# Attention summed over the normalised rows before its weight matrix, column scores off TensorE, and a last batch that ends in two halves

### Which function is being tuned?

```python
# x: 4 x 512 token numbers; H = 64 features, E = 16 experts of F = 128, two chosen
h = einsum('btkh,ohk->bto', emb[clip(x + (-4..4))], W) + b     # 9-tap window of the embedding
z = layernorm(h);  p = z @ W_att                               # 64 x 64
e = leaky_relu((p @ a1)[:, :, None] + (p @ a2)[:, None, :], 0.01)
h = h + elu(softmax(e) @ p)
z = layernorm(h);  logits = z @ gate_w + gate_b
w = softmax(top2(logits))
moe = sum over the 2 chosen experts of w * (relu(z @ w1[e] + b1[e]) @ w2[e] + b2[e])
out = h + layernorm(z + moe) * gamma + beta
```

### What does the change do?

The attention is summed over the normalised rows and the weight matrix comes after: `zv` holds 63 features of z1 times the column weight, and the column weight itself (the 64th feature is minus the sum of the others). Four wide products (64 x 512) go to two halves of a bank, ScalarE copies them (`sums_t`), and four products with `att_w` give the rows and the denominator. The small products of `project` are gone: GpSimd multiplies z1 by a row (`sum_f2`) and VectorE reduces it. `keep_z2` places the normalised rows beside the gates before they are turned, so that `add_first_rows` adds b2 and the residual in one pair of products of 256 columns per half; `begin_down` is gone. Each batch has an output tile of its own. The last batch is copied and folded in two halves, into two banks, gamma is multiplied in before the deviation is known, and four operations write the output. The large weight loads wait for another gather, the w1 rotation is in two parts, and the lists of all engines are reordered.

```diff
@@ SyncE
-            sp.wait_ge(gathered[2][TILES - 1], 16)
+            sp.wait_ge(gathered[3][1], 16)
             sp.dma_start(rows_raw[:, :], rows_bc.to_broadcast([PARTS, 2 * H])).then_inc(bc_in, 16)
...
-                             y_out[b % 2][:, :, :].rearrange("p q h -> p (q h)")).then_inc(out_stored[b], 16)
+                             y_out[b][:, :, :].rearrange("p q h -> p (q h)")).then_inc(out_stored[b], 16)
@@ GpSimd
+            def sum_f2(b):
+                pool.wait_ge(wa_made, 1)
+                pool.wait_ge(z1_made, b + 1)
+                if b > 1:
+                    pool.wait_ge(f2_diff_made, b - 1)
+                pool.tensor_tensor(f2_prod[b % 2][:, :, :], z1[b % 2][:, :, 0, :], over_tiles(f2_row), ALU.mult).then_inc(f2_prod_made, 1)
+
+            def keep_z2(b):
+                pool.wait_ge(z2_made, b + 1)
...
+                pool.tensor_copy(gates[:, :, H:2 * H], z2[b % 2][:, :, 0, :]).then_inc(z2_kept, 1)
...
             gather(1, 2)
+            gather(1, 3)
             gather(2, 0)
-            gather(1, 3)
             gather(2, 1)
+            gather(2, 2)
             gather(2, 3)
-            gather(3, 1)
+            gather(3, 0)
             pool.wait_ge(const_made, 3)
             inverse_deviation(0, 0)
-            gather(2, 2)
-            gather(3, 0)
+            gather(3, 1)
             gather(3, 2)
+            sum_f2(0)
+            rotate_gate()
+            inverse_deviation(0, 1)
             gather(3, 3)
@@ ScalarE
+            def copy_sums(b):
+                act.wait_ge(sums_ps, b + 1)
+                act.activation(sums_t[:, :], bank_b[:, :], ACT.Copy).then_inc(sums_made, 1)
...
+            def empty_last_down():
+                act.wait_ge(down_ps, BATCHES * PAIRS)
+                act.wait_ge(fold_ps, BATCHES - 1)
+                for now in halves:
+                    act.activation(moe[:, now], down_bank[:, now], ACT.Copy).then_inc(moe_made, 1)
@@ TensorE
-                for q in range(TILES):
-                    last = nc.tensor.matmul(small_nh(b)[:, q, :], z[0:H, q * PARTS:(q + 1) * PARTS], wh, start=True, stop=True)
-                last.then_inc(h_ps, 1)
...
-                    for i in range(TILES):
-                        last = nc.tensor.matmul(att_ps[:, i, :], probs[:, j, i * PARTS:(i + 1) * PARTS], hv[b % 2][:, j, :],
...
+                    a = j % 2
+                    last = nc.tensor.matmul(bank_b[a * H:(a + 1) * H, :], zv[b % 2][:, j, :], probs[:, j, :], start=(j < 2), stop=(j >= 2))
+                last.then_inc(sums_ps, 1)
+
+            def weigh_sums(b):
+                pe.wait_ge(sums_made, b + 1)
+                for q in range(TILES):
+                    last = nc.tensor.matmul(att_ps[:, q, :], sums_t[:, q * PARTS:(q + 1) * PARTS], att_w[:, :], start=True, stop=True)
+                last.then_inc(att_done, 1)
...
-                nc.tensor.matmul(down_bank[0:H, :], unfold[:, :], z2_t[b % 2][0:H, :], start=True, stop=False)
-                nc.tensor.matmul(down_bank[H:2 * H, :], b2_rows[H:2 * H, :], gates_t[b % 2][H:2 * H, :], start=True, stop=False)
+            def add_first_rows(b):
+                for a in range(2):
+                    now = slice(a * SEQ // 2, (a + 1) * SEQ // 2)
+                    nc.tensor.matmul(down_bank[a * H:(a + 1) * H, now], first_w, gates_t[b % 2][:, now], start=False, stop=False)
...
+            def fold_last():
+                for a in range(2):
+                    pe.wait_ge(moe_made, BATCHES + a)
+                    for q in range(2 * a, 2 * a + 2):
+                        last = nc.tensor.matmul(folded_last[a][:, q - 2 * a, :], moe[:, q * PARTS:(q + 1) * PARTS], fold[:, :], start=True, stop=True)
+                    last.then_inc(fold_ps, 1)
@@ VectorE
+                dve.wait_ge(f2_prod_made, b + 1)
+                linked(nc.vector.tensor_reduce(f2_cols[:, :], f2_prod[n][:, :, :], axis=AX, op=ALU.add))
...
-                nc.vector.tensor_tensor(hv[n][:, :, 0:H], small_nh(b)[:, :, 0:H], hv[n][:, :, H:NH].to_broadcast([PARTS, TILES, H]),
-                                        ALU.mult).then_inc(hv_made, 1)
+                nc.vector.tensor_tensor(zv[n][:, :, 0:ONE], z1[n][:, :, 0, 0:ONE], zv[n][:, :, ONE:H].to_broadcast([PARTS, TILES, ONE]),
+                                        ALU.mult).then_inc(zv_made, 1)
...
+                linked(nc.vector.tensor_tensor(att[:, :, :], t["centred"][:, :, :], over_tiles(gamma_bc), ALU.mult))
+
+            def write_last_y():
...
+                for q in range(TILES):
+                    last = nc.vector.scalar_tensor_tensor(y_out[BATCHES - 1][:, q, :], att[:, q, :], t["rstd"][:, q:q + 1],
+                                                          h1_beta[BATCHES - 1][:, q, :], ALU.mult, ALU.add)
+                last.then_inc(out_made, 1)
...
             scores(0)
             make_probs(0)
-            rotate_weights()
-            finish_attention(0)
+            norm_h0(1)
             copy_windows(3, 1)
+            rotate_weights(0)
+            make_z1(1)
+            finish_attention(0)
             norm_h1(0)
-            norm_h0(1)
-            make_z2(0)
             norm_h0(2)
-            make_z1(1)
-            make_spread()
+            make_z2(0)
+            scores(1)
+            make_z1(2)
+            make_probs(1)
             dve.wait_ge(dve_chain, numbered)
             dve.wait_ge(gates_zero, 1)
             choose_experts(0)
             weigh_experts(0)
-            scores(1)
-            make_probs(1)
+            finish_attention(1)
```

More of the change, by code:

```diff
@@ L63, in tower @@
         taps = turned_raw[:, 2 + 2 * H:].rearrange("h (k o) -> h k o", k=TAPS)
[L64 to L67, removed]
+        a_rep = sb("a_rep", [H, 2 * PARTS])
+        gate_w = sb("gate_w", [H, E])
+        att_raw = sb("att_raw", [PARTS, 2 * H])
+        att_w = sb("att_w", [PARTS, NH])
+        wf = sb("wf", [PARTS, 2 * PARTS + H])
+        f2_row = wf[:, 2 * PARTS:]
+        f2_prod = [sb(f"f2_prod{n}", [PARTS, TILES, H]) for n in range(2)]
+        f2_cols = sb("f2_cols", [PARTS, TILES])
         rows_raw = sb("rows_raw", [PARTS, 2 * H])
@@ L89, in tower @@
         exp_r = sb("exp_r", [PARTS, TILES])
-        hv = [sb(f"hv{n}", [PARTS, TILES, H + 1]) for n in range(2)]
+        zv = [sb(f"zv{n}", [PARTS, TILES, H]) for n in range(2)]
+        sums_t = sb("sums_t", [PARTS, SEQ])
         probs = sb("probs", [PARTS, TILES, SEQ])
@@ L123, in tower @@
         y_gam = sb("y_gam", [PARTS, TILES, H])
-        y_out = [sb(f"y_out{n}", [PARTS, TILES, H]) for n in range(2)]
+        y_out = [sb(f"y_out{b}", [PARTS, TILES, H]) for b in range(BATCHES)]
         bank = [ctx.enter_context(nc.psum_tensor(f"bank{n}", [PARTS, 512], f32)) for n in range(8)]
@@ L133, in tower @@
         folded = bank_b[:, 0:TILES * H].rearrange("p (q h) -> p q h", q=TILES)
+        folded_last = [t[:, 0:2 * H].rearrange("p (q h) -> p q h", q=2) for t in (bank_b, bank_c)]
+        halves = [slice(a * SEQ // 2, (a + 1) * SEQ // 2) for a in range(2)]
         logits_psum = bank_c[:, 0:TILES * E].rearrange("p (q e) -> p q e", q=TILES)
@@ L444, in _ @@
             copy_windows(3, 2)
+            copy_last_rows(3)
+            save_h0(2)
             copy_windows(3, 3)
-            save_h0(2)
-            copy_last_rows(3)
+            copy_z1(1)
+            exps(1)
+            copy_convolution(3)
             copy_z2(0)
-            copy_z1(1)
             exp_gap(0)
-            copy_convolution(3)
+            copy_sums(1)
+            copy_gates(0)
+            exp_negative_part(1)
+            copy_z1(2)
             save_h0(3)
-            copy_gates(0)
-            exps(1)
+            copy_z2(1)
             hide(0, 0)
-            exp_negative_part(1)
             hide(0, 1)
+            exp_gap(1)
             hide(0, 2)
-            copy_z1(2)
             hide(0, 3)
[L461 to L465, removed]
             exps(2)
             copy_gates(1)
+            hide(0, 4)
+            copy_sums(2)
+            hide(0, 5)
+            hide(0, 6)
+            exp_negative_part(2)
             hide(0, 7)
-            exp_negative_part(2)
             empty_down(0)
@@ L615, in gate @@
                 for q in range(TILES):
-                    last = nc.tensor.matmul(logits_psum[:, q, :], z2_t[b % 2][0:H, q * PARTS:(q + 1) * PARTS], gate_w, start=True, stop=True)
+                    last = nc.tensor.matmul(logits_psum[:, q, :], z2_t[b % 2][0:H, q * PARTS:(q + 1) * PARTS], gate_w[:, :], start=True, stop=True)
                 last.then_inc(logits_ps, 1)
@@ L627, in spread_gates @@
                 for a in range(SPREAD):
-                    half = slice(a * H, (a + 1) * H)
-                    nc.tensor.matmul(spread_banks[a][:, :], spread[half, a, :], gates_t[0][half, :], start=True, stop=True).then_inc(spread_ps, 1)
+                    rows = slice(a * QUARTER, (a + 1) * QUARTER)
```

(153 more changed lines are left out.)

254 lines of the change are left out of this document (125 added, 129 removed).

### What did one profiled run look like?

The page is one execution under the profiler, slowest core; times in us unless marked ns, Lnnn a source line. Parts: engine busy times, 40 slices in busy tenths (PEclk is TensorE's granted clock), DMA queues, the critical chain, the costliest instruction groups (busy, mean ns, idle before and its releaser), DMA issues.

```text
span 156.9 us, 2446 instructions
## 1 busy us (share of the span) xinstructions
PE 134.3 (86%) x795; PEld 76.2 (49%) x795; DVE 101.8 (65%) x378; ACT 62.0 (40%) x132; POOL 41.7 (27%) x53
## 2 busy tenths in 40 slices
PE   0998894799999999999979699999899898899720
PEld 0985562588767562473912366572345222322320
DVE  3987566647989889969654978957967114620342
ACT  2114353043533226656326065442762625651500
POOL 4877785001620002220000400001930700000370
PEclk9999999699999999999999999999999999999975
DMA  4577847950000156000046600026620046600011
GB/s 104 119 221 219 233 146 198 312 215 4 0 0 0 58 170 183 5 2 0 13 138 206 191 0 0 8 59 200 205 78 0 8 130 206 215 22 0 0 59 46
DMA packets 7904, 15.58 MB, mean 99 GB/s; under 512 B 1732, under 2 KB 2500, under 8 KB 7876
## 3 DMA queue, kind: packets, MB, share of 16 engines
q1 hardware_dynamic: 6416, 10.51, 21.5%
q0 software_dynamic: 1280, 4.72, 10.4%
q10 hardware_dynamic: 196, 0.21, 0.5%
HBM read 14.77 MB, written 0.66 MB: 98 GB/s over the span
## 4 chain that ended last, share of the span: by engine, by line
PE 43%; DMA 18%; issue 17%; POOL 12%; DVE 5%; ACT 2%; SPq 1%; DVEq 0%; POOLq 0%
PE bank L638 10%; PE bank L650 8%; DMA win<-gate_rows 8%; POOL win L264 8%; PE bank L567 5%; DMA win<-in_emb,window_at 5%; PE bank L600 5%; DMA gate_rows<-gates_t 3%; POOL ln_rstd L271 3%; PE bank L549 2%; PE bank L643 2%; DVE gated L1019 2%; PE bank L616 2%; DMA out<-y_out 1%; PE bank L657 1%
## 5 line engine op out<-in xcount | busy, mean ns | idle before, releaser
L416 ACT ACTIVATE hidden<-bank 128x512 f32<-128x512 f32 x64 | 34.3, 600 | 33.8 <-PE bank L638 29.1
L638 PE MATMUL bank<-gated,w_sb 64*128 64x512 f32 x128 | 34.8, 626 | 3.8 <-DVE gated L1019 2.7
L271 POOL TENSOR_TENSOR ln_rstd<-ln_var,minus_half 128x4 f32<-128x4 f32 x12 | 13.5, 1123 | 90.9 <-DVE ln_var L918 90.9
L1019 DVE TENSOR_TENSOR gated<-win,z_t 128x512 f32<-128x512 f32 x30 | 20.5, 700 | 15.0 <-DMA win<-gate_rows 14.9
L650 PE MATMUL bank<-hidden,ffn_raw 128*64 128x512 f32 x128 | 29.7, 600 | 0.0
L638 PEld LDWEIGHTS bank<-gated,w_sb 64*128 64x128 f32 x128 | 11.8, 185 | 17.8 <-DVE gated L1019 10.5
L264 POOL DMA_INDIRECT win<-in_emb,window_at x16 | 16.8, 1051 | 5.7 <-issue 4.5
L650 PEld LDWEIGHTS bank<-hidden,ffn_raw 128*64 128x64 f32 x128 | 8.3, 136 | 19.0 <-issue 13.0
L600 PEld LDWEIGHTS bank<-hv,probs 128*128 128x128 f32 x128 | 14.6, 192 | 1.4 <-issue 1.4
L600 PE MATMUL bank<-hv,probs 128*128 128x65 f32 x128 | 15.0, 275 | 0.2
L549 PE MATMUL bank<-ident,win 128*128 128x128 f32 x64 | 10.4, 289 | 4.7 <-DMA win<-in_emb,window_at 4.6
(11 more groups left out here) (121 smaller groups left out, 176.6 us busy)
## 6 DMA issues: line engine op xcount, KB each, us to landing
win<-gate_rows SPq DMA_DIRECT2D x60, 128.0 KB, 3.0
ffn_raw<-in_ffn_cols SPq DMA_DIRECT2D x1, 544.0 KB, 10.9
last_sb<-in_last_rows SPq DMA_DIRECT2D x2, 260.0 KB, 6.7
w_sb<-in_w SPq DMA_DIRECT2D x1, 512.0 KB, 9.9
out<-y_out SPq DMA_DIRECT2D x4, 128.0 KB, 2.0
win<-in_emb,window_at POOLq DMA_INDIRECT x16, 4.0
turned_raw<-in_turned_small ACTq DMA_DIRECT2D x1, 176.5 KB, 3.5
conv_w<-in_conv_chunks SPq DMA_DIRECT2D x1, 160.0 KB, 2.8
```

The costliest lines, as they stand in the source:

```text
L271: pool.tensor_tensor(t["rstd"][:, :], t["var"][:, :], minus_half[:, :], ALU.pow).then_inc(rstd_made[n], 1)
L416: act.activation(hidden[:, 2 * (n % HIDDEN_PAIRS) + a, :], up_banks[2 * (n % 2) + a][:, :], ACT.Relu).then_inc(hidden_made, 1)
L638: nc.tensor.matmul(up_banks[2 * (n % 2) + a][:, :], w1_sb[half, pair, :], gated[half, pair, :], start=True, stop=True).then_inc(up_ps, 1)
L1019: nc.vector.tensor_tensor(gated[:, pair, :], gate_rows_now, z2_t[b % 2][:, :], ALU.mult).then_inc(gated_made, 1)
```

### How long did it take before?

| | before |
|---|---|
| median of the runs | 159.37 us |
| profiled execution, its span | 158.73 us, 156.9 us |
| TensorE busy (x instructions) | 134.3 us, 86% (x795) |
| VectorE busy | 101.8 us, 65% |
| ScalarE busy | 62.0 us, 40% |
| GpSimd busy | 41.7 us, 27% |
| TensorE busy, 0 to 28.2 us | 19.28 of 28.20 us |
| TensorE busy, 28.2 to 53.1 us | 24.76 of 24.90 us |
| TensorE busy, 89.0 to 111.7 us | 20.80 of 22.70 us |
| TensorE busy, 146.4 to 156.9 us | 2.94 of 10.50 us |

### Faster or slower?

Change in run time: -7.3%.

The kernel after took 146.85 us (median of five runs, 146.76 to 149.18) against 159.37 us before (158.44 to 163.05): a ratio of 0.927, 95% interval 0.919 to 0.934.

The account below looks back on a forecast made before the run. TensorE was taken to bound the middle, busy for 86% of the span. From 159.4 us, 8.9 for products and 2.3 for the tail came off and 2.7 for waits came back: about 151 us, 147 to 156 in 8 of 10 cases.

Parts of the forecast that it names:

- The price of the products: Attention, projection and opening of the expert sum, per batch: 3.55 us of new TensorE products in place of 5.77.
- all 8.9 us of them count: TensorE's products over all batches: about 2.2 us saved a batch, 8.9 in all, shortening the time unless waits replace them.
- 2.7 us back: Waits for weights and gate rows: 2 to 3 us of the 8.9 lost again, entered as 2.7 in the sum.
- The tail: Kernel's end: store wait gone, gamma scaling under the power on GpSimd, copying by halves hiding part of a fold; about 2.3 us.
- the last output's wait of 0.89 us for a store: At the end: the last output starts 0.89 us late, waiting for a store only because its tile is shared.
- The delays in the front: At the start: loads begin 4 to 5 us later, last gather queues behind the gate weights' rotation; nothing won there.

Follow-up runs that it names:

- two later runs of the new front: Kernel after with five zero-weight pairs of down products added, 151.97 us; kernel after with batch 1's gates turned after the attention, 149.64 us.

### Why was the prediction near, and which of its steps failed?

The main cause, outright: between the first up product (TensorE's first product with the experts' first weight matrix, at 56.77 us before and 58.43 us after) and the last down product TensorE is the limit for most of the time, and there the change took 10.15 us off. About half of it, 5.2 us, are products that are gone, and nearly half, 4.5 us, are waits of TensorE that the kernel after, with its new lists, no longer has. With five zero-weight pairs of down products put back into the new kernel, 4.3 us of TensorE work, it took 151.97 us instead of 146.85; in the traces 3.15 us of that work show (89.7 against 86.5 us from the second up product to the end), and the waits stayed away (0.8 us). Reordering the last batch alone in the old kernel, with no product removed, gave a ratio of 0.987, about 2.0 us, of which about 1.0 lies in this stretch and 0.8 behind it. How much of the 4.5 us is the order's alone stays open: with half of the attention's products left out of the old kernel, its order kept, the waits for gated rows fell too, from 2.7 to 1.4 us.

- **The price of the products was right.** Forecast were 3.55 us a batch for the new attention and for adding b2 and the residual, against 5.77 us before. The trace after has 1.94 us for the four wide products of the attention, 1.08 for the products with `att_w`, and 0.48 for the short pair that adds b2 and the residual (69.32 to 69.80 us), 3.50 together; the wide products of the second batch took 3.07 us, where the granted clock fell to 0.50. The Trainium skill, "TensorEngine Tiling (Array Packing)", section Performance Considerations, recommends for a streamed operand of at most 64 columns to swap the stationary and the streamed side and use two column tiles. The trace agrees, at one column more than that: sixteen products that streamed 65 columns took 3.76 us, four that stream 512 columns in two column halves took 1.94, to which the products with `att_w` add 1.08.
- **That all 8.9 us of them count was wrong.** The prediction summed the saving over four batches, 8.9 us, and took 2.7 us back for waits around the weight loads and the gate rows. Behind the first up product the work that went is 5.2 us: two attentions with their small products (2 x (4.76 - 3.02)), three of the old pairs that opened the expert sum, 1.01 us each, against four short pairs, 0.48 us each (3.03 - 1.92), and a turn of 0.59 us that moved ahead of it. Ahead of it the products of two attentions and one opening went as well, and the first up product did not come earlier: 58.43 us against 56.77 in the profiled runs, 56.86 and 57.08 in two later runs of the new front. The profiled run had a granted clock of 0.50 from 22 to 28.5 us and a mean of 0.57 from 49 to 53 us; in the two later runs it was 1.00 from 26 to 53 us, so the 1.4 to 1.6 us between them go with the clock of that one run. In the old kernel, half of the attention's products left out brought that mark forward by 1.86 of 3.76 us.
- **The waits that went were missing from the sum.** The prediction counted no gain from the order of the lists. TensorE's waits behind the first up product fell from 5.5 to 1.0 us. They were waits for gated rows, whose gates pass through DRAM (2.7 us), for normalised rows (1.9) and for ScalarE's `hidden` (0.9); only for the first did a run move the step that they wait for. In the old list 6.9 us of TensorE work stood between the turn of batch 1's gates and its first up product (74.45 to 81.37 us), in the new one 11.6 us (69.32 to 80.95); with that turn moved to where 6.7 us follow it, VectorE waited 1.31 us for gate rows again and the kernel took 149.64 us; 1.4 us of this lie behind batch 1's first up product, 0.75 ahead of it. The Trainium skill, "DMA: Bandwidth & Descriptors", section Rules for kernel authors, says to issue a DMA early, compute meanwhile and wait late; this run agrees.
- **The tail was over-estimated**: 2.3 us forecast, 1.51 measured. From the end of the power on GpSimd to the written output it is 0.97 us instead of 2.22, although four short writes cost 0.87 us where one cost 0.42; the copy and fold in halves gave 0.48 us; and from the written output to the end of the span it is 0.22 us more. The reason given for the last output's wait of 0.89 us for a store was wrong too: it was not the shared output tile alone. With the old shared tiles and an earlier fold and norm of batch 2 it was gone.
- **The delays in the front were named rightly but are not shown to be its limit.** The old wait of 3.14 us for a gather beside the weight loads is gone. The weight loads start 3.9 us later (25.75 against 21.88 us), and GpSimd waits 7.05 us for weight rows ahead of the last gather. With that gather issued first, idle products in TensorE's early waits and the granted clock at 1.00 from 16 to 48 us, the first up product came at 57.65 us, within the 56.86 to 58.43 us of the new front without these changes.

Products 5.2 us, waits 4.5 and a remainder of about 0.5 that no row names make up the middle, the tail adds 1.5 and the profiled front loses 1.7: 10.0 us between the two profiled runs. The other 2.5 us of the 12.5 between the medians are in no trace: the profiled run was 1.9 us above the median after and 0.6 below the median before. The later runs of the new front make it likely, but do not show, that the runs near 146.8 us lose nothing in the front. Against the 10.0 us the forecast gain of 8.5 us was 1.5 too small: products less what it took back came out 2.7 too large and the tail 0.8, while the waits and the remainder, 5.0 us, were missing. So the forecast of 151 us came near in part by luck, as errors of opposite sign offset each other.

What holds the front stays open. VectorE is nearly full there. Busy us per stretch (length, then TensorE, weight loads, VectorE, ScalarE, GpSimd, granted clock, DMA), the kernel before and the kernel after:

```profile
30.00:40.00 10.00, 9.99 (x82) 8.00 (x80) 5.72 (x17) 3.11 (x7) 0.91 (x2) 0.91 0.37 143
40.00:50.00 10.00, 9.92 (x79) 7.06 (x76) 8.89 (x52) 4.00 (x10) 3.42 (x3) 1.00 0.00 0
```

```profile
30.00:40.00 10.00, 9.77 (x72) 5.90 (x72) 9.33 (x31) 4.05 (x10) 3.68 (x4) 1.00 0.43 150
40.00:50.00 10.00, 7.75 (x52) 4.57 (x52) 9.18 (x29) 4.31 (x11) 3.32 (x4) 0.96 0.01 2
```

VectorE works 18.5 of these 20 us after, 14.6 before, and TensorE, which was full, now has gaps. That the limit passed from TensorE to VectorE's list would fit; no run took work from VectorE there, so it is not shown, and no run of the new front kept the clock at 1.00 all the way.

### What carries over to other kernels?

Count saved work by the stretch it lies in: a microsecond of TensorE work was worth 0.7 to 0.9 us behind the first up product, in two runs, and about half of one ahead of it, in one. When work is put back or taken out, look at the clock of the group next to it before its time is read as the work's. When a list is reordered together with the arithmetic, add up the waits of the old trace as a term of its own, and ask how much other work stands between a step and its use across DRAM. A wait for a store need not call for another buffer; ask first why the store is late.

### What was not expected of the hardware?

The granted clock fell to the lower level (1.2 GHz) behind two short waits. The kernel after in windows (columns as above):

```profile
18.00:20.00 2.00, 1.23 (x12) 0.98 (x10) 1.93 (x11) 1.14 (x2) 1.46 (x2) 1.00 0.82 263
...
21.00:22.00 1.00, 0.60 (x5) 0.34 (x3) 0.39 (x1) 0.46 (x2) 0.81 (x2) 0.97 0.85 212
22.00:23.00 1.00, 0.64 (x3) 0.64 (x4) 0.30 (x1) 0.00 (x0) 1.00 (x1) 0.50 0.42 171
...
24.00:26.00 2.00, 2.00 (x7) 0.59 (x5) 0.69 (x1) 0.11 (x1) 1.18 (x2) 0.50 0.72 184
```

No single wait of TensorE there was longer than 0.77 us, and it stayed at 0.50 up to 28 us with the engine busy. In the two later runs of the same front it fell at the same place but was back at 1.00 (2.4 GHz) by 26 us. With six idle products in these waits the clock stayed at 1.00 from 16 to 34 us and fell later instead, to a mean of 0.67 between 40 and 50 us, behind the wait of 1.49 us for the last gather.
